# Scale rows of the quantised down weights on ScalarE's DMA queue, asked for two groups ahead

**Profile.** One profiled execution on the slowest core, in us unless ns is written; L12 is line 12 of the kernel. 1 busy time (PEld: TensorE's weight loads), 2 busy tenths in 40 slices (PEclk: granted clock), 3 DMA queues, 4 the chain that ended last, 5 costly groups with the idle time before them and its releaser, 6 DMA issues.

```text
span 416.5 us, 4748 instructions; the slowest of 8 cores (408.9 to 416.5 us)
## 1 busy us (share of the span) xinstructions
PE 334.1 (80%) x1535; PEld 216.4 (52%) x1535; DVE 216.2 (52%) x635; ACT 124.9 (30%) x339; POOL 104.9 (25%) x130
## 2 busy tenths in 40 slices
PE   0798897967939957976778899999998799538994
PEld 0597656644525534543434455555554467327772
DVE  6647470657524605625356433344541868664764
ACT  3443212240322420430200121111223268205562
POOL 2334050022312303302100312111111368302553
PEclk9999599898997986996989999999998999957999
DMA  7999979636779897896954698977775556000000
GB/s 202 255 313 339 322 195 201 159 101 145 154 256 227 187 282 139 238 285 130 226 154 153 205 229 236 326 218 234 206 232 144 156 168 216 0 0 2 2 2 25
DMA packets 25299, 75.64 MB, mean 182 GB/s; under 512 B 3326, under 2 KB 4122, under 8 KB 25268
## 3 DMA queue, kind: packets, MB, share of 16 engines
q1 hardware_dynamic: 17712, 56.39, 43.6%
q0 software_dynamic: 7040, 18.44, 21.7%
q10 hardware_dynamic: 516, 0.44, 0.5%
HBM read 78.61 MB, written 0.32 MB: 190 GB/s over the span
## 4 chain that ended last, share of the span: by engine, by line
PE 56%; DVE 16%; DMA 11%; ACT 7%; POOL 5%; issue 5%; DVEq 0%; ACTq 0%
PE bank L1271 13%; DMA sb_l_ctx_twice<-in_f_down_scale_rows 11%; PE bank L1160 10%; PE bank L1260 3%; PE bank L1232 3%; PE bank L1188 3%; PE bank L912 3%; PE bank L718 3%; DVE sb_f_gate L1793 2%; PE bank L1201 2%; ACT sb_qT L1768 2%; ACT sb_probs L1035 1%; PE bank L1246 1%; PE bank L706 1%; PE bank L54 1%
## 5 line engine op out<-in xcount | busy, mean ns | idle before, releaser
L1271 PE MATMUL bank<-sb_weights,sb_heads 128*128 128x512 f32 x128 | 65.4, 659 | 0.8 <-DVE sb_heads L1146 0.8
L1160 PE MATMUL bank<-sb_weights,sb_x_normed_turned 128*128 128x512 f32 x128 | 61.3, 609 | 0.7 <-ACT sb_x_normed_turned L318 0.7
L945 POOL TENSOR_TENSOR sb_probs<-sb_probs,sb_a_rtotal 128x256 f32<-128x256 f32 (+1 forms) x16 | 10.8, 674 | 147.7 <-DVE sb_a_rtotal L1137 147.7
L1271 PEld LDWEIGHTS bank<-sb_weights,sb_heads 128*128 128x128 f32 x128 | 26.4, 218 | 28.8 <-issue 27.6
L1146 DVE COPY sb_heads<-bank 128x512 f32<-128x512 f32 x16 | 11.1, 691 | 43.4 <-PE bank L1260 43.4
L1160 PEld LDWEIGHTS bank<-sb_weights,sb_x_normed_turned 128*128 128x128 f32 x128 | 23.0, 196 | 19.1 <-issue 18.0
L1012 ACT ACTIVATE sb_qT<-bank 128x512 f32<-128x512 f32 x16 | 9.6, 597 | 77.8 <-PE bank L1201 77.8
L1246 PE MATMUL bank<-sb_ident,sb_probs 128*128 128x128 f32 x48 | 9.5, 315 | 24.6 <-DVE sb_probs L945 19.9
L232 POOL TENSOR_TENSOR sb_weights_low<-sb_weights,sb_weights_high 128x384 fp32r<-128x384 f32 (+2 forms) x18 | 23.3, 1319 | 17.2 <-ACT sb_weights_high L224 17.1
L1819 PEld LDWEIGHTS bank<-sb_f_x_part,sb_wide_weights 128*128 128x128 bf16 x336 | 20.9, 102 | 7.7 <-issue 3.5
L1819 PE MATMUL bank<-sb_f_x_part,sb_wide_weights 128*128 128x128 bf16 x336 | 22.2, 226 | 0.9 <-ACT sb_f_x_part L1757 0.7
(11 more groups left out here) (271 smaller groups left out, 668.2 us busy)
## 6 DMA issues: line engine op xcount, KB each, us to landing
sb_weights<-in_a_w SPq DMA_DIRECT2D x72, 512.0 KB, 5.8
sb_wide_weights<-in_a_w SPq DMA_DIRECT2D x8, 512.0 KB, 12.5
sb_wide_weights<-in_f_down POOLq DMA_DIRECT2D x7, 512.0 KB, 10.8
sb_wide_weights<-f_minus_down_zeros POOLq DMA_DIRECT2D x7, 512.0 KB, 11.7
sb_wide_weights<-in_f_gate_up POOLq DMA_DIRECT2D x7, 512.0 KB, 6.6
sb_wide_weights<-f_minus_gate_up_zeros POOLq DMA_DIRECT2D x7, 512.0 KB, 9.1
sb_weights<-in_f_down SPq DMA_DIRECT2D x5, 512.0 KB, 5.6
sb_weights<-in_f_gate SPq DMA_DIRECT2D x4, 512.0 KB, 4.1
```

Of the source, the lines that this page charges most:

```text
L1160: last = pe.matmul(q_ps[g][:, :], m.xT[:, k, :], w[:, i * D:(i + 1) * D], start=(k == 0), stop=(k == KT - 1))
L1271: last = pe.matmul(y_ps[:, :], o[:, h, :, :].rearrange("p b r -> p (b r)"), w[:, c], start=(g == 0 and h == 0), stop=(g == G - 1 and h == ...
```

**Starting point.**

| what | value |
|---|---|
| time, median of 3 runs | 421.28 us (419.57 to 423.75) |
| the profiled execution | 418.35 us |
| its span on the slowest core | 416.5 us |
| PE, DVE, ACT, POOL busy | 80%, 52%, 30%, 25% |
| mean rate of the DMA engines | 182 GB/s |
| share of the chain that ended last: wait for scale rows | 11% |

**Computes.**

```python
# L1_xattn: 32 query heads, 8 key/value heads (the 8 "groups"), head size 128
q, k = rms_norm(q, q_norm_w), rms_norm(k, k_norm_w)
probs = softmax(einsum('bhgqd,bhkd->bhgqk', qg, k) * scale)
out = einsum('bhgqk,bhkd->bhgqd', probs, v).reshape(...) @ Wo
...
# L3_ffn: H = 512, I = 1792, groups of 128 rows share scale and zero
dequantize = lambda w, s, z: (w - repeat(z, 128)) * repeat(s, 128)
gate, up = silu(x @ dequantize(gate_w, gate_s, gate_z)), x @ dequantize(up_w, up_s, up_z)
x = x + (gate * up) @ dequantize(down_w, down_s, down_z)
```

**Change tried.** The loads of the scale rows move from GpSimd's program to ScalarE's. The first three pairs are issued as ScalarE enters the normed layer, ahead of its wait for the turned tokens. Pairs 3, 4 and 5 are issued in groups 2, 3 and 4, after the copy of the transposed probabilities, once the pair that last used the buffers has been consumed. The semaphore of the gate/up loads becomes two, used in turn.

```diff
     def scalar(act):
         if not rotary:
+            beside.scalar(act, None)
             act.wait_ge(m.s_xT, turned(layer))
...
-    s_gu, s_down, s_first = S("gate_up_loaded"), S("down_loaded"), S("down_first_loaded")
+    s_gu, s_down, s_first = [S(f"gate_up_loaded_{i}") for i in range(2)], S("down_loaded"), S("down_first_loaded")
...
-        pool.wait_ge(s_gu, 16 * (i + 1))
+        pool.wait_ge(s_gu[i % 2], 16 * (i // 2 + 1))
...
-    def load_scales(pool, i, buffers):
+    def load_scales(act, i, buffers):
 
         if i >= 3:
-            pool.wait_ge(s_wd, 2 * (i - 2))
+            act.wait_ge(s_wd, 2 * (i - 2))
         for j in range(2):
-            pool.dma_start(buffers[j][:, :], scale_row(FIRST + 2 * i + j)).then_inc(s_scale[i % 3], 16)
+            act.dma_start(buffers[j][:, :], scale_row(FIRST + 2 * i + j)).then_inc(s_scale[i % 3], 16)
...
                 quantised.add_gate_up(pool, g - 1)
-            if g < QT // 2 - 1:
-                quantised.load_scales(pool, g, first.staging[g % 3])
         beside_latent.beside = latent_gpsimd
+
+        def latent_load(act, g):
+
+            for i in range(3) if g is None else [g + 1] if 2 <= g <= QT // 2 - 3 else []:
+                quantised.load_scales(act, i, first.staging[i % 3])
+        beside_latent.scalar = latent_load
```

More of the change, by code:

```diff
@@ L1690, in load_gate_up @@
     def load_gate_up(pool, i):
-        pool.dma_start(gu[:, 2 * i:2 * i + 2, :], m.d["f3_gate_up"][2 * i:2 * i + 2].rearrange("t p n -> p t n")).then_inc(s_gu, 16)
+        pool.dma_start(gu[:, 2 * i:2 * i + 2, :], m.d["f3_gate_up"][2 * i:2 * i + 2].rearrange("t p n -> p t n")).then_inc(s_gu[i % 2], 16)
     ph.load_gate_up = load_gate_up
```

**Forecast.** The prediction took a ring of dependences, not TensorE's work, to bound the attention groups, with DMA engines limiting the gain. 421.3 us less 15.6 (three pairs) and 1.5 (early rows) gave about 404 us, between 395 and 414.

**After the run.** Change in run time: -3.0%.

The changed kernel takes 409.9 us (median of 4 runs) against 421.46 us before: ratio 0.9695, 95% interval 0.9606 to 0.9784. The profiled execution took 407.82 us, with a span of 405.8 us on its slowest core.

A forecast was written before the change was run, and what follows sets the result against it.

The forecast's parts named there:

- The three waits go, with their clock tail: Normed attention layer: VectorE's three waits for scale rows vanish, worth up to 19.9 us plus 3 x 2.4 us, 27 us.
- A move of the loads off GpSimd's queue, from behind the gate/up traffic, helps: Twelve row loads leave GpSimd's queue, where 1 MB of gate/up traffic per group precedes them; no separate size given.
- The DMA engines take part of it back: In the loop, a pair of groups can't come under about 28 us, so three pairs gain 5.2 us each, 15.6 together.
- rows moved out of the crowd: Rows asked for before the first group leave the crowded stretch, giving back 1 or 2 us (1.5 in the sum).
- the rival that TensorE would wait for weights as long as VectorE had waited for rows: Full DMA engines make TensorE wait for weights instead; time stays at about 420 us; within 1% was given 0.07.
- ScalarE's six issues at the layer's start are hidden behind the first products: At the layer's start, ScalarE's six extra issues were taken as hidden behind the first group's products, costing nothing.
- The sum: Whole kernel: 421.3 - 15.6 - 1.5, about 404 us.

**Why the direction and rough size were right, and which step was wrong.**

**The main cause: the lead.** In the kernel before, VectorE stood three times (up to five on other cores) for scale rows that had been asked for one group earlier, 21.7 us in all, and TensorE behind it for 19.9 us. Asking two groups ahead brings the gain on either queue: with the longer lead on GpSimd's old queue and the first three pairs asked for in group 0, the kernel took 403.46 us against 422.41 us for the kernel before beside it, and with the loads on ScalarE's queue but only one group ahead it took 416.24 us. On GpSimd's queue the lead shortened VectorE's waits from 19.3 to 24.3 us (over the cores) to 5.9 to 10.7 us; on ScalarE's, with the first pairs in group 0 as well, it left at most 1.1 us, but there TensorE waited 3.2 to 7.9 us for weights, which it never did on GpSimd's queue, and the kernel took 402.21 us, hardly less. The changed kernel's loop, from the first to the last row maximum, fell from 108.9 to 89.6 us.

**"The three waits go, with their clock tail": right.** No wait for rows is left in the trace, and the eight output products take 3.60 us in both groups looked at, where they took 6.04 us after a wait, in a stretch with a granted clock of 0.71 between the levels of 1.2 and 2.4 GHz. The two groups looked at now show 1.00, the level of 2.4 GHz.

**"A move of the loads off GpSimd's queue, from behind the gate/up traffic, helps": mostly not so.** The queue alone brought 1.4% (0.4 to 2.4%), and the waits stayed at 15.6 to 20.2 us. The Trainium skill, "DMA: Bandwidth & Descriptors", section "Issuing engines are not separate DMA queues", says that DMAs started by any of these engines run on the same 16 DMA engines and interleave, and that starting them from several engines saves only the time of issuing. The runs agree with the first part: one group ahead, a pair's two rows took 9.7 and 12.9 us (medians) from issue to landing on ScalarE's queue and 9.5 and 11.8 us on GpSimd's.

**"The DMA engines take part of it back": right in kind, too large in size.** The prediction took a pair of groups to need 28.2 us of full DMA engines, from 33.4 us, and so 15.6 us of gain, plus 1.5 us for rows moved out of the crowd: 17.1 us. The loop gained 19.3 us: in the mean a pair of its groups fell from 31.1 to 25.6 us (two sevenths of 108.9 and 89.6 us), and the two looked at took 24.3 us, with the engines at 1.00 to 1.01 of their time. So 28.2 us was no lower bound. The pair that it was read from had moved 7.2 MB (20.5 us at 230 GB/s and 12.9 us at 196 GB/s), the two groups of 24.3 us moved 5.5 MB (at 235 and 215 GB/s), and the stretches behind them, from 142.3 to 178 us, ran at 254 to 292 GB/s. What the sum missed is that transfers can be put off: the streamed weights took 18.9 us (median, 88 to 196 us) from issue to landing, against 6.8 us before, and the buffers asked for ahead hid nearly all of that. The limit still shows, as 5.2 us of TensorE waiting for weights on core 0 (1.7 to 7.0 us over the cores); the rival that TensorE would wait for weights as long as VectorE had waited for rows did not come true. With the twelve row loads and the wait for them left out altogether, TensorE never waited for weights in the loop and the kernel took 395.06 us, 7.2 us less than the best placing of them (402.21 us).

**"ScalarE's six issues at the layer's start are hidden behind the first products": wrong, and this is the failed step.** On core 0 they occupied ScalarE's queue from 72.33 to 80.34 us, 5.31 us of it in the first alone. The copy that the first key/value products need stands behind them in program order; over the cores it slid from 73.1 to 81.2 us, TensorE idled 4.80 us for it on core 0, and the first row maximum slid from 89.0 to 94.4 us. With the same issues placed in group 0 the kernel took 402.21 us against the changed kernel's 407.82 us. The same section of the Trainium skill calls the time of issuing a DMA usually small beside the DMA; here the six took 5.6 to 10.0 us over the cores, about as long as these loads took to land (medians of 6.6 to 10.9 us over the cores), so for this place the measurement decides otherwise.

How much of that start is ScalarE's time and how much comes from the early transfers themselves is settled only roughly. The first row maximum came at 91.1 us with ScalarE's issues moved behind its copy, and at 88.8 us with them in group 0 (89.4 us on GpSimd's queue). With all early loads on GpSimd's queue it came at 91.1 us too, though GpSimd issued them from 64.74 us on and ScalarE from 72.33 us (core 0). By that run the transfers are worth about 1.7 us (91.1 - 89.4) of the 5.4 us. Neither TensorE, VectorE nor ScalarE waits for a DMA in that stage; VectorE has 1.7 us more of idle time for which the profile names no reason, so how the transfers cost this is open. ScalarE's program order is left as the cause of most of the rest: moving the issues behind the copy alone brought back 3.3 us of it.

**The sum.** 404 us was predicted, 409.9 us measured. The loop's gain was undersized by 2.2 us (19.3 against 17.1), and the start, taken as free, cost 5.4 us; the two errors have opposite signs, and that the forecast lies as near as it does is in part luck. By the mean spans of the cores the gain is 12.2 us, and 19.3 - 5.4 leaves 13.9. The remaining 1.7 us lie behind the loop, where four cores instead of two had a lower granted clock (0.87 to 0.92 against 0.93 or more) and took 4 to 5 us longer than the others; why is open.

**What to carry to other kernels.**

When an engine waits for a load of its own, first lengthen the lead, and change the queue only for a reason of its own: here the lead was worth 4.6% on the old queue and the queue 1.4% without the lead. A load issued from a compute engine is an instruction in that engine's order; put it where the engine waits anyway, not ahead of the operation that opens a stage. When a removed wait lets the DMA engines run full, look at the time to landing and at how deep the prefetch is, rather than at the busy share alone, for what is given back.

**What had not been expected.**

An issue on ScalarE has no fixed cost. At the layer's start the first of the six took 3.2 to 5.3 us over the eight cores, while in group 0 the first took 0.40 us on every core. On core 0 the DMA engines were busy for 1.03 of the time from 70 to 82 us, on the other cores for 0.77 to 1.07. Full DMA engines alone do not explain it: later in the same kernel, on core 0, ScalarE issued a pair of rows while the engines were busy for 1.00 of the time (146 to 149 us), and its first issue took 0.33 us, as such issues did on every core (0.33 or 0.34 us):

```profile
147.24 0.33 ACTq L1709 DMA_DIRECT2D sb_l_x_twice<-in_f_down_scale_rows  x1
147.61 0.76 ACTq L1709 DMA_DIRECT2D sb_l_ctx_twice<-in_f_down_scale_rows  x1
```

This points to something that the layer's start has and the loop has not: the issues moved behind the copy were about as slow there (3.1 to 5.1 us for the first). What it is stays open.

Full DMA engines did not mean a full rate: two groups of the changed kernel had shares of 1.01 and 1.00 at 235 and 215 GB/s, while the kernel before moved 230 GB/s in a stretch with a share of 0.87.
